# Two transformer layers in fp32 on one core: the order of score and turned-score matmuls in each key tile of the plain attentions

### What does this kernel compute?

```python
x = x + _L0_attn_ref(_layernorm(x), L0_attn_Wqkv, L0_attn_Wo)   # attention 0 (rotary)
x = x + _L0_ffn_ref(_layernorm(x), ...)                          # 8 experts
x = x + _L1_attn_ref(_layernorm(x), ...)                         # attention 1
x = x + _L1_ffn_ref(_layernorm(x), ...)                          # relative attention, 32 experts

# in each plain attention, with (b, 1024, 16, 8) q, k, v:
scores = jnp.einsum('bqhd,bkhd->bhqk', q, k) * scale
attn = jax.nn.softmax(scores, axis=-1)
out = jnp.einsum('bhqk,bkhd->bqhd', attn, v)
```

### Which lines change?

In each key tile of a plain attention's `position`, PE's queue holds the scores for the head two ahead in front of the two turned blocks of the present head; before, it held them behind. No instruction is added or taken away; the waits move with their matmuls.

```diff
@@ position(n, block, s, first=False, ahead=True, rows_next=True)
                     e.wait_ge(m_in[s], 32 * (NH // SLOTS * a + block + 1))
                     for kt in range(QT):
-                        turned(n, s, 2 * kt)
-                        turned(n, s, 2 * kt + 1)
                         if ahead:
                             if kt == 0:
                                 e.wait_ge(qk_in[s2], 128 * (NH // SLOTS * a + block + (s >= 2) + 1))
                             scores(n + 2, s2, kt)
+                        turned(n, s, 2 * kt)
+                        turned(n, s, 2 * kt + 1)
                         if kt < 2 and not first:
                             values(n - 1, (s - 1) % SLOTS, QT - 2 + kt)
```

### What does the profiler show before the change?

The page is one execution under the profiler, slowest core; times in us unless marked ns, Lnnn a source line. Parts: engine busy times, 40 slices in busy tenths (PEclk is TensorE's granted clock), DMA queues, the critical chain, the costliest instruction groups (busy, mean ns, idle before and its releaser), DMA issues.

```text
span 2305.4 us, 44523 instructions
## 1 busy us (share of the span) xinstructions
PE 2110.5 (92%) x14656; PEld 1308.9 (57%) x14656; DVE 1574.1 (68%) x2113; ACT 1256.5 (55%) x2193; POOL 585.5 (25%) x561
## 2 busy tenths in 40 slices
PE   4799999689984999999499999999999999976998
PEld 2344444367762344443267777777777777754776
DVE  4799998456655999995656666566666666655666
ACT  1588888256641788887244444444444444433443
POOL 1000000268861000000132222222222222213554
PEclk8799999599996899999799999999999999987999
DMA  7344443221105444442510000011000000013554
GB/s 235 111 124 106 121 112 81 64 100 64 46 1 166 102 106 122 110 116 70 156 31 24 24 24 24 24 31 29 24 24 24 24 24 24 25 50 126 200 190 159
DMA packets 87433, 185.35 MB, mean 80 GB/s; under 512 B 17808, under 2 KB 50576, under 8 KB 81936
## 3 DMA queue, kind: packets, MB, share of 16 engines
q1 hardware_dynamic: 87376, 184.64, 27.8%
HBM read 149.84 MB, written 36.57 MB: 81 GB/s over the span
## 4 chain that ended last, share of the span: by engine, by line
PE 40%; issue 5%; POOL 3%; DVE 2%; DMA 1%; SPq 1%; ACT 0%; POOLq 0%; DVEq 0%; ACTq 0%
PE PS L713 18%; PE PS L547 10%; PE PS L742 5%; PE PS L708 4%; PE PS L698 2%; POOL BIG_r L1643 2%; POOL PR_r L1637 1%; PE PS L768 1%; DMA rope<-r_dram 0%; PE PS L568 0%; DVE st L909 0%; DVE xn L921 0%; DMA Qs<-g_dram 0%; DMA Ws_r<-w_stack 0%; DMA q_stack<-hl 0%
## 5 line engine op out<-in xcount | busy, mean ns | idle before, releaser
L1101 DVE TENSOR_REDUCE M<-PS 128x1 f32<-128x1024 f32 x512 | 605.8, 1220 | 71.8 <-PE PS L612 67.6
L1363 ACT ACTIVATE PR<-PS 128x512 f32<-128x512 f32 x1024 | 535.9, 589 | 125.1 <-PE PS L632 124.3
L1120 DVE TENSOR_REDUCE M<-PS 128x1 f32<-128x1024 f32 x256 | 313.5, 1225 | 236.1 <-PE PS L713 236.1
L632 PE MATMUL PS<-Qs_r,Ks_r 32*128 32x512 f32 x1024 | 370.8, 505 | 1.7 <-ACT PR L1363 1.2
L1391 ACT ACTIVATE BIG<-PS 128x512 f32<-128x512 f32 x256 | 153.0, 598 | 334.6 <-PE PS L547 334.6
L642 PE MATMUL PS<-PR,Va 128*32 128x256 f32 x4096 | 322.0, 399 | 0.0
L612 PE MATMUL PS<-Ks_r,Qs_r 32*128 32x512 f32 x1024 | 266.6, 517 | 44.1 <-DVE hl L1023 17.3
L632 PEld LDWEIGHTS PS<-Qs_r,Ks_r 32*128 32x128 f32 x1024 | 152.1, 185 | 250.8 <-ACT PR L1363 178.0
L1380 ACT ACTIVATE PR<-PS,M 128x1024 f32<-128x1024 f32 x256 | 284.9, 1113 | 12.3 <-DVE M L1120 12.3
L547 PE MATMUL PS<-ident,PR 128*128 128x128 f32 x2080 | 273.1, 275 | 3.7 <-DVE PR L1232 1.9
L547 PEld LDWEIGHTS PS<-ident,PR 128*128 128x128 f32 x2080 | 240.2, 141 | 51.0 <-issue 21.3
(11 more groups left out here) (161 smaller groups left out, 2822.1 us busy)
## 6 DMA issues: line engine op xcount, KB each, us to landing
Qs_r<-q_stack SPq DMA_DIRECT2D x320, 128.0 KB, 2.6
Ks_r<-k_stack SPq DMA_DIRECT2D x320, 128.0 KB, 3.0
Qs<-g_dram SPq DMA_DIRECT2D x30, 1024.0 KB, 4.7
o_dram<-Ob SPq DMA_DIRECT2D x96, 128.0 KB, 2.3
Ks<-g_dram SPq DMA_DIRECT2D x10, 1024.0 KB, 4.7
q_stack<-hl SPq DMA_DIRECT2D x36, 256.0 KB, 3.0
k_stack<-hl SPq DMA_DIRECT2D x36, 256.0 KB, 3.9
Ks<-in_kv SPq DMA_DIRECT2D x32, 128.0 KB, 2.1
```

What stands on the lines that cost most here:

```text
L632: e.matmul(bank(RING[(x if x < 4 else x + 1) % 3]), Ks_r[rows_, s, kt * P:(kt + 1) * P], Qs_r[rows_, s, qh * GW:(qh + 1) * GW], start=True ...
L1101: e.tensor_reduce(M[:, s, qt:qt + 1], PS[:, 2 + 2 * (qt % 2):4 + 2 * (qt % 2), :] .rearrange("p a b -> p (a b)"), AX.X, ALU.max, negate=Tr ...
L1120: e.tensor_reduce(M[:, s, qt:qt + 1], PS[:, 2 * (qt % 2):2 * (qt % 2) + 2, :] .rearrange("p a b -> p (a b)"), AX.X, ALU.max, negate=True). ...
L1363: e.activation(PR[:, kt % 4, qh * GW:(qh + 1) * GW], bank(RING[(x if x < 4 else x + 1) % 3]), ACT.Exp, scale=SCALE).then_inc(exp_done, 1)
```

### How fast was the old version?

| | before |
|---|---|
| median of 3 runs | 2306.72 us (2305.95 to 2307.05) |
| profiled execution, time / span | 2307.15 us / 2305.4 us |
| PE busy | 2110.5 us (92%) |
| PE weight loads busy | 1308.9 us (57%) |
| DVE busy | 1574.1 us (68%) |
| ACT busy | 1256.5 us (55%) |
| POOL busy | 585.5 us (25%) |
| scores matmul (L612), 1024 of them | 266.6 us busy, 517 ns each |
| turned matmul (L632), 1024 of them | 370.8 us busy, 505 ns each |
| values matmul (L642), 4096 of them | 322.0 us busy, 399 ns each |
| row maximum (L1101, DVE), 512 of them | 605.8 us busy, 1220 ns each |
| exponential (L1363, ACT), 1024 of them | 535.9 us busy, 589 ns each |

### What did the forecast say?

PE and ACT together were taken to set the pace; 0.20 + 3 x 0.08 = 0.44 us a head at most, taken as 0.3, times 62 heads gave 18.6 us less: 2288 us, 0.8% faster, range 2266 to 2312.

### Faster or slower?

The edit hardly moved the run time (-0.41%).

| | before | after |
|---|---|---|
| median | 2307.61 us (2305.95 to 2315.57, 7 runs) | 2298.05 us (2294.57 to 2307.63, 7 runs) |
| ratio | | 0.9959, 95% interval 0.9944 to 0.9973 |
| profiled execution, time / span | 2307.15 / 2305.4 us | 2298.05 / 2296.3 us |

The kernel became 0.41% faster, (1 - 0.9959) x 2307.6 = 9.5 us with an interval of 6.2 to 12.9 us. 18.6 us had been forecast. The measured median lies in the stated range, but the gain is about half of the forecast.

The account below looks back on a forecast made before the run.

Parts of the forecast that it names:

- PE and ACT set the pace together: Plain attentions, 10.42 us a head: values, turned block, exponential, next turned block form the loop that sets the pace.
- DVE only follows: Plain attentions: DVE, busy 9.59 us of a 10.42 us head, follows the PE and ACT loop with idle gaps.
- the gain lies where the second turned block waits for ACT: There the scores run before the second turned block instead of after it, so the values start sooner; 0.44 us a head at most.
- The danger it named: Turned blocks stand behind the scores' wait on DVE; if ACT loses 0.3 us a head, 2325 us; chance of slower 0.17.
- the sum of 0.3 us a head: Gain on the path of a head, at most 0.44 us, taken as 0.3 us; over 62 heads 18.6 us.
- 0.20 us for tile 0: Key tile 0: scores start 0.20 us after the second turned block, a spacing counted as gain.
- 0.08 us for each of tiles 3, 5 and 7: Key tiles whose second turned block waits on ACT; spacing of tile 2 taken as an estimate, 3 x 0.08 us.
- ACT's own order: Expected to hold back part of the 0.44 us a head, so 0.3 us was taken.
- where neither waits the order costs nothing either way: Score and turned matmuls start within 0.01 us of each other when both are free, so their order was given no cost.
- DVE's gaps to close: DVE's idle gaps of 0.38 and 0.47 us a head, ending on the scores, were to close without setting the pace.

### Why the direction was right and the size was wrong by half

**The main cause.** The kernel gained because in each head the values matmuls no longer stand behind score matmuls that start late. A head is the work on one attention head, 10.38 us before. The second turned block of its key tile 0 waits for ACT, and behind it in the queue the scores started 0.20 us after it in one half of the heads and 0.10 us after it in the other half. No other engine held them: the trace shows no wait on one ahead of them, halving DVE's work left both spacings at 0.20 and 0.10 us, and queued first they start within 0.01 us of the first turned block. With the scores moved in front in tile 0 alone, a head went from 10.38 to 10.23 us, and the whole kernel from 2308.83 to 2302.74 us by the medians (8.8 us, 5.3 to 12.2, by the ratio of 0.9962). The whole change makes it 10.185 us a head, 0.195 us less. From the first to the last head's maxima the two attentions together took 9.7 us less, and the timed runs 9.5 us (6.2 to 12.9).

**What the prediction had right.** It held that PE and ACT set the pace together, that DVE only follows although it is busy 92% of the time, and that the gain lies where the second turned block waits for ACT. With the row maximum taken over half of the keys, so that DVE works about half as long, a head stayed at 10.38 us in the old order and at 10.185 us in the new one. The danger it named, turned blocks stuck behind the wait for a maximum, did not come about in the steady heads. It did at the start of each attention: the first turned block came 6.6 us after the first copy of maxima instead of 5.5 us, behind scores that waited for DVE, and the first four heads took as long as before (42.4 and 42.6 us against 42.3 and 42.7 us). With the scores between the two turned blocks that block came after 5.5 us again, and the four took 41.8 and 41.9 us. So 60 heads with scores ahead times 0.195 us, 11.7 us, is more than the 9.7 us that the traces show.

**What it had wrong: the sum of 0.3 us a head.** It added 0.20 us for tile 0 and 0.08 us for each of tiles 3, 5 and 7, 0.44 us at most, kept 0.3 because ACT's own order would hold part of it back, and took this 62 times, 18.6 us. Only 60 heads issue scores ahead, which is 0.6 us of the miss. The terms, by the traces:

| term, us a head | forecast | measured |
|---|---|---|
| tile 0 | 0.20 | 0.15, the mean of heads with 0.20 and 0.10 |
| tiles 3 and 5 | 0.16 | 0.16 |
| tile 7 | 0.08 | 0, read from the traces: the next head's second turned block waits for the last exponential all the same |
| gross | 0.44, cut to 0.3 | 0.31, seen whole as 0.32 with the scores between the turned blocks |
| first turned block taken up later | not in the sum | 3 x 0.04 = 0.12 (0.11 by the means over 24 heads) |
| net | 0.3 | 0.19, seen as 0.195 |

That the cut from 0.44 to 0.3 met the gross gain was in part luck. The reason given, ACT's order, accounts for the 0.08 us of tile 7; the other 0.05 us is tile 0, sized by a single head whose spacing was above the mean. What failed is the step "where neither waits the order costs nothing either way". It took equal starts on PE for equal ends for ACT. The matmuls do start within 0.01 us of each other in both orders, but the exponential begins 0.65 us after the first turned block when the scores are queued ahead of it, and 0.61 us after when they are queued behind. By the trace three of these blocks stand on the path of a head, those of tile 4 (after the double values), tile 6, and tile 1: ACT was idle until they were done, for 0.71, 0.21 and 0.41 us in the head read. Another 0.12 us a head is 7 us over the 60 heads, most of the 9.1 us by which the gain fell short. The kernel with the scores placed between the two turned blocks shows that it is the order: the exponential began 0.60 us after the first turned block again, a head took 10.06 us, and the time was 2290.48 us against 2308.83, 18.7 us less by the ratio. That this equals the forecast for the other order comes of the 0.3 us a head, which met the gross gain, and is no proof of the forecast.

The Trainium skill, page "TensorE: Matmul & The Clock Gate", section "The cost: per-tile semaphore tail", says that semaphore increments of matmuls packed into one array at the same time are written one after another, at about 26 ns each and 4.7 ns for each tile. An estimate from that page for two score tiles and one increment more ahead of the turned block is 26 + 2 x 4.7 = 36 ns; this case's traces agree, with 0.04 us. That the increment, and not the matmuls ahead, is the larger part of it was not tried here.

**A smaller slip.** The prediction expected DVE's gaps to close. They hardly did: DVE was idle for 10.42 - 9.59 = 0.83 us of a head before and for 10.19 - 9.38 = 0.81 us after.

**What stays open.** Why the scores of tile 0 started 0.20 us late in half of the heads and 0.10 us in the rest was not tried; the two kinds are heads in different buffer slots of the unrolled loop. And the profiles can't tell how much of the timed difference comes from the clock at the end of the attentions. That last head took 19.6 us in both attentions of the traced kernel before, at a granted clock of 0.50 (1.2 GHz), and 16.1 us in both of the changed one, at 1.00 (2.4 GHz), with the same instructions. In the three traced kernels in which tiles 1 to 7 have the old order it took 19.1 to 19.6 us all six times; in the three others it took 16.1 us four times, 18.8 and 23.1 us. So an effect of the order on the clock there is neither shown nor ruled out. What the heads gained, 9.7 us, doesn't contain it.

### What carries over to other kernels?

When independent matmuls are packed into row groups and one of them feeds the critical engine, queue that one first, then the by-products, then whichever block has to wait: here the order critical, by-product, waiting block gave 18.7 us, by-product first only 9.5 us. Price a reordering at both ends of an instruction, its start on its engine and the moment its consumer starts. And take the period of a loop over several trips before reading a spacing off one: here a single head showed 0.20 us where the mean was 0.15.

### What was not expected of the hardware?

- A turned block that starts at the same time as two score matmuls in other row groups is taken up by an idle ACT 0.60 to 0.62 us after its start if it is first in the queue, and 0.64 to 0.65 us after if the scores are.
- The stretch behind the last exponential of attention 1, the same instructions in all six traced kernels, took 1212.0 to 1216.6 us, and the granted clock fell to 0.50 for the last head of an attention in some profiles and stayed at 1.00 in others.
